# A two-layer transformer kernel: order of DVE's blocks, gate, prologue and PE loop

### Which function is being tuned?

```python
xn = _layernorm(x)
x = x + _L0_attn_ref(xn, u, v) + _L0_ffn_ref(xn, ...)     # layer 0
xn = _layernorm(x)
x = x + _L1_attn_ref(xn, ...) + _L1_ffn_ref(xn, ...)      # layer 1

def _L0_attn_ref(qz, u, v):               # 16 channels of 64, 8 pairs of channels per batch
    qz_u, qz_v = (qz @ u.T * SCALE), (qz @ v.T * SCALE)   # split to (b, c, s, 64)
    F  = einsum('bcsr,bctr->bcst', qz_u, qz_v)
    qh = sigmoid(F)
    v1 = einsum('bcst,bctr->bcsr', qh, qz_v)
    v2 = einsum('bcst,bcsr->bctr', qh, qz_u)
    return (v1 @ u + v2 @ v) * SCALE

def _L0_ffn_ref(X, Wr, Wqkv, Wo):         # 8 experts, each picks 64 tokens of a batch by its logits
    logits = sigmoid(einsum('bth,eh->bte', X, Wr))
    vals, I = top_k(logits, 64)
    # attention inside each expert's picked tokens, weighted by vals, scatter-added at I

def _L1_ffn_ref(x, w_gate, w_up, w_down): # hidden 384 = 3 tiles of 128
    h = silu(x @ wg.T) * (x @ wu.T)
    return h @ wd.T
# _L1_attn_ref: a causal linear attention with k, q, v of 64 and low-rank blocks (prefix sums over tokens)
```

### Which lines change?

Five edits. (1) In even halves DVE turns the blocks of the next pair ahead of emptying the half's sum, where it did so after. (2) The token-major rows of the first loop pair are made by PE transposes that ACT copies out, in place of DVE's block transpose and 16 DMAs. (3) The first gate and up tiles of layer 1's feed-forward stand in half 3 behind the values, in place of half 5. (4) In the prologue ACT normalises the odd batches with a shift and a scale, and PE works batches in pairs, with the logits of two batches in separate partitions. (5) PE runs batch 1 in straight code and then three rounds of two batches.

```diff
-FULL_STEPS = {1: [("back", 0)], 2: [("norm", 0)], 3: [("kq", 0), ("v", 0)], 12: [("down", 0)], 15: [("yo", 0), ("yo", 1)]}
-FULL_STEPS |= {h: [("gate", f), ("up", f)] for h, f in ((5, 0), (6, 1), (9, 2))}
+FULL_STEPS = {1: [("back", 0)], 2: [("norm", 0)], 3: [("kq", 0), ("v", 0), ("gate", 0), ("up", 0)], 12: [("down", 0)], 15: [("yo", 0), ("yo", 1)]}
+FULL_STEPS |= {h: [("gate", f), ("up", f)] for h, f in ((6, 1), (9, 2))}
...
 # SP
-            move_rows(E - 2, E // 2 - 1, 0)
-            move_tokens(0, 0, first_blocks)
-            move_rows(E - 1, E // 2 - 1, 1)
+            for par in range(2):
+                move_rows(E - 2 + par, E // 2 - 1, par)
...
 # DVE, prologue
             def part_rows(h):
                 dve.wait_ge(s_rstd, h + 1)
-                for n in range(h * X_PART, (h + 1) * X_PART):
-                    if n >= 2:
-                        dve.wait_ge(s_xT, n - 1)
-                    normalised(xn_g[:, n % 2], n, mv1[:, n, :, 0:1], rstd1[:, n].unsqueeze(2)).then_inc(s_xn, 1)
+                odd, even = h * X_PART + 1, h * X_PART
+                nc.vector.scalar_tensor_tensor(shift1[:, odd], mv1[:, odd, :, 0], -1.0, rstd1[:, odd], ALU.mult, ALU.mult)\
+                  .then_inc(s_shift, 1)
+                if h:
+                    dve.wait_ge(s_xT, even - 1)
+                normalised(xn_g[:, 0], even, mv1[:, even, :, 0:1], rstd1[:, even].unsqueeze(2)).then_inc(s_xn, 1)
...
 # DVE, before the halves
             prep_v(0, 1)
-            dve.wait_ge(s_prep_w, 1)
-            turn(0, 0, first_blocks)
             expert_rows(E - 1, 1, E // 2 - 1)
...
 # DVE, in each half
+                    if o == 0:
+                        if not some_before:
+                            for n in range(2):
+                                dve.wait_ge(s_ymv[n], 16 * E)
+                        turn(i, j)
                     evac_o(g, j, o, some_before)
                     for r in range(ROUNDS):
                         if second and Y_AT[r] == h:
                             add_y(r, i - 1)
-                    if o == 0:
-                        if not some_before:
-                            for n in range(2):
-                                dve.wait_ge(s_ymv[n], 16 * E)
-                        turn(i, j, later_blocks)
...
 # ACT, prologue
-            pairs(fori_of(act), transposed)
+            def odd_rows(n):
+                act.wait_ge(s_shift, n // 2 + 1)
+                if n >= 2:
+                    act.wait_ge(s_xT, n - 1)
+                for k in range(TB):
+                    ins = nc.scalar.activation(xn_g[:, 1, k], x_all[:, n, k], ACT.Identity, bias=shift1[:, n, k:k + 1],
+                                               scale=rstd1[:, n, k:k + 1])
+                ins.then_inc(s_xna, 1)
+
+            odd_rows(1)
+            for n in range(0, B, 2):
+                transposed(n, 0)
+                transposed(n + 1, 1)
+                if n + 3 < B:
+                    odd_rows(n + 3)
...
 # ACT, before the halves
+            def prep_tok(k, w, bk):
+                act.wait_ge(s_prep_full, prep_index(0, k) + 1)
+                copy(tok[:, 1, w].rearrange("p k c -> p (k c)"), bk[:]).then_inc(s_prep_free, 1)
...
+            prep_tok(3, 1, bank[2])
+            prep_tok(4, 0, bank[3])
...
 # PE, prologue
+            def logits(pair):
+                pe.wait_ge(s_xnT, 2 * pair + 2)
+                for g in range(2):
+                    ins = mm(bank[2][g * 64:g * 64 + 32], wr_b[:, pair * 32:pair * 32 + 32], xn1T[:, 2 * pair + g],
+                             pair == 0, pair == B // 2 - 1)
+                return ins
...
 # PE, before the halves
             probabilities_back(*last)
+            prep(0, 3, 1, 0, bank[2])
             attend(*last)
+            prep(0, 4, 1, 0, bank[3])
             expert_out(*last)
...
-            pe.wait_ge(s_prep_free, 6)
+            pe.wait_ge(s_prep_free, 8)
             iteration(0, True, False)
-            with pe.Fori(1, B) as i:
-                iteration(i, True, True)
+            iteration(1, True, True)
+            with pe.Fori(1, B // 2) as m:
+                for n in range(2):
+                    iteration(m * 2 + n, True, True)
             iteration(B, False, True)
```

More of the change, by code:

```diff
@@ L201, in prep_index, with moved_count @@
 def prep_index(g, k):
-    return g * 2 + 3 + k
+    return 3 + k if is_first(g) else g * 2 + 5 + k
+def moved_count(i, j):
+    return (i + (j > 0)) * MOVED
 def is_first(g):
@@ L231, in scatter_bank @@
         def scatter_bank(i):
-            return x_bank(("sc", 0), not isinstance(i, int))
+            return x_bank(("sc", 0), not (isinstance(i, int) and i == 0))
         x_all = sb("x_all", [P, B, TB, D])
@@ L250, in build @@
         mv_s, rstd_s, ve = sb("mv_s", [P, TB, 2]), sb("rstd_s", [P, TB]), sb("ve", [P, TB])
+        shift1 = sb("shift1", [P, B, TB])
         mv1, ve1, rstd1 = sb("mv1", [P, B, TB, 2]), sb("ve1", [P, B, TB]), sb("rstd1", [P, B, TB])
@@ L322, in build @@
         wr_w = take_upper(E)
-        wr_b = take_upper(B * (E * B + 1))
+        wr_b = take_upper(B // 2 * (E * B // 2 + 1))
         xn_g = take_upper(2, TB, D)
@@ L357, in build @@
         y_sb, tg = kmin, kexp
-        first_blocks = view(arena[:, at[0] - 6 * T:at[0] - 4 * T], (2, T))
         pc = [take(2, T), take(2, T)]
@@ L375, in build @@
         w_hl = [u_w_hl, sb("v_w_hl", [P, 2, PAIRS * D], F32R)]
-        later_blocks = sb("blocks", [P, 2, T])
+        blocks = sb("blocks", [P, 2, T])
         def th_of(un):
@@ L395, in build @@
         s_stats, s_rstd = sem("stats_ready"), sem("rstd_ready")
+        s_shift, s_xna = sem("shift_ready"), sem("odd_xn_ready")
         s_xn, s_xT, s_xnT = sem("xn_ready"), sem("xn_transposed"), sem("xn1T_ready")
@@ L550, in _, with move_tokens @@
             load_rows(0)
+            def move_tokens(i, j):
+                sp.wait_ge(s_turned, i * PAIRS + j)
+                for r in range(QUARTERS):
+                    for a in range(QUARTERS):
+                        sp.dma_start(tok[32 * r:32 * r + 32, (j + 1) % 2, :, :, 32 * a:32 * a + 32].rearrange("t w k c -> t (w k) c"),
+                                     blocks[32 * a:32 * a + 32].rearrange("t w (k r c) -> t (w k) r c", k=TB, r=QUARTERS)[:, :, r])\
+                          .then_inc(s_moved[j], 16)
             for j in range(1, PAIRS):
-                move_tokens(0, j, later_blocks)
+                move_tokens(0, j)
                 if j == 2:
@@ L558, in batch @@
                 for j in range(PAIRS):
-                    move_tokens(n, j, later_blocks)
+                    move_tokens(n, j)
                     if j == 1 and more:
@@ L692, in _ @@
             dve.wait_ge(s_first, 16 * len(first_consts))
-            nc.vector.tensor_copy(wr_b.rearrange("p (b s) -> p b s", b=B)[:, :, 0:E * B:B],
-                                  wr_w.unsqueeze(1).broadcast_to([P, B, E])).then_inc(s_wr, 1)
+            nc.vector.tensor_copy(wr_b.rearrange("p (b s) -> p b s", b=B // 2)[:, :, 0:E * B // 2:B // 2],
+                                  wr_w.unsqueeze(1).broadcast_to([P, B // 2, E])).then_inc(s_wr, 1)
             for h in range(1, X_PARTS):
@@ L727, in _ @@
             nc.vector.tensor_tensor(tk_rank, tk_pos, tk_mask, ALU.mult).then_inc(s_tk, 1)
-            rank_of, value_of = (rvT[:, a].rearrange("p k (e b) -> p k e b", e=E) for a in range(2))
+            rank_of, value_of = (rvT[:, a].rearrange("p k (g e b) -> p k g e b", g=2, e=E) for a in range(2))
             def low_rows(n, par):
@@ L740, in selections @@
                 return nc.vector.tensor_tensor(sels[par][:, blocks].rearrange("p k (e q) -> p k e q", e=E),
-                                               rank_of[:, blocks, :, n].unsqueeze(3).broadcast_to([P, blocks.stop - blocks.start, E, KSEL]),
+                                               rank_of[:, blocks, n % 2, :, n // 2].unsqueeze(3).broadcast_to([P, blocks.stop - blocks.start, E, KSEL]),
                                                iota1.unsqueeze(1).unsqueeze(1).broadcast_to([P, blocks.stop - blocks.start, E, KSEL]),
@@ L747, in _ @@
             for k in range(TB):
-                ins = nc.vector.tensor_copy(values_hl[:, :, k, 2:2 + E], value_of[:, k].rearrange("p e b -> p b e"))
+                ins = nc.vector.tensor_copy(values_hl[:, :, k, 2:2 + E].rearrange("p (b g) e -> p b g e", g=2),
+                                            value_of[:, k].rearrange("p g e b -> p b g e"))
             link(ins)
             for k in range(TB):
-                ins = nc.vector.tensor_tensor(values_hl[:, :, k, 2 + E:], value_of[:, k].rearrange("p e b -> p b e"),
-                                              values_hl[:, :, k, 2:2 + E], ALU.subtract)
+                ins = nc.vector.tensor_tensor(values_hl[:, :, k, 2 + E:].rearrange("p (b g) e -> p b g e", g=2),
+                                              value_of[:, k].rearrange("p g e b -> p b g e"),
```

(64 more changed lines are left out.)

### Where does the old version spend its time?

The page is one execution under the profiler, slowest core; times in us unless marked ns, Lnnn a source line. Parts: engine busy times, 40 slices in busy tenths (PEclk is TensorE's granted clock), DMA queues, the critical chain, the costliest instruction groups (busy, mean ns, idle before and its releaser), DMA issues.

```text
span 1466.6 us, 24503 instructions
## 1 busy us (share of the span) xinstructions
PE 1389.9 (95%) x7806; PEld 793.9 (54%) x7806; DVE 903.6 (62%) x1559; ACT 688.9 (47%) x1058; POOL 44.1 (3%) x41
## 2 busy tenths in 40 slices
PE   6999798899998999999999999999999999999968
PEld 3566444455564555555565555555655555555534
DVE  8868443366655665656655656556555666566657
ACT  3556344444443544454444543454544454454421
POOL 4000400000000000000000000000000000000000
PEclk9999899999999999999999999999999999999988
DMA  6012222112221212221112211221212111221110
GB/s 207 1 31 66 43 35 31 26 29 35 30 30 31 33 27 30 36 32 31 26 26 39 36 29 24 36 34 28 30 29 36 32 26 27 38 30 27 25 30 8
DMA packets 302620, 51.37 MB, mean 35 GB/s; under 512 B 280545, under 2 KB 300769, under 8 KB 302465
## 3 DMA queue, kind: packets, MB, share of 16 engines
q1 hardware_dynamic: 302128, 47.82, 19.4%
q0 software_dynamic: 336, 1.64, 0.3%
HBM read 11.64 MB, written 4.19 MB: 11 GB/s over the span
## 4 chain that ended last, share of the span: by engine, by line
issue 85%; DVE 1%; PE 1%; POOL 1%; ACT 0%; POOLq 0%; DVEq 0%
PE psum L1231 1%; DVE arena L917 0%; DVE arena L923 0%; DVE arena L915 0%; POOL u_w_hl L608 0%; POOL v_w_hl L608 0%; POOL rstd_s L623 0%; POOL up_hl L608 0%; DVE arena L939 0%; PE psum L1575 0%; DVE xn_s L663 0%; POOL u_w_hl L605 0%; POOL v_w_hl L605 0%; DVE x_all L932 0%; POOL up_hl L605 0%
## 5 line engine op out<-in xcount | busy, mean ns | idle before, releaser
L1172 ACT ACTIVATE arena<-psum 128x1024 f32<-128x1024 f32 x504 | 476.0, 1030 | 636.5 <-PE psum L1231 636.3
L1231 PE MATMUL psum<-arena 128*64 128x512 f32 x2016 | 466.0, 605 | 26.0 <-DMA arena<-blocks 14.6
L1231 PEld LDWEIGHTS psum<-arena 128*64 128x64 f32 x2016 | 135.0, 138 | 290.0 <-issue 244.7
L1231 PE MATMUL psum<-u_parts,v_parts 64*128 64x512 f32 x1536 | 199.5, 404 | 11.9 <-issue 11.2
L1231 PE MATMUL psum<-v_parts,u_parts 64*128 64x512 f32 (+1 forms) x1568 | 201.9, 397 | 0.0
L866 DVE TENSOR_SCALAR o_hl<-psum,sums 128x512 fp32r<-128x512 f32 x126 | 94.4, 749 | 162.1 <-PE psum L1231 162.1
L1231 PEld LDWEIGHTS psum<-u_parts,v_parts 64*128 64x128 f32 x1536 | 141.7, 187 | 93.1 <-issue 45.3
L1231 PEld LDWEIGHTS psum<-v_parts,u_parts 64*128 64x128 f32 (+1 forms) x1568 | 145.3, 184 | 81.5 <-issue 51.1
L868 DVE SCALAR_TENSOR_TENSOR o_hl<-psum,sums,o_hl 128x512 fp32r<-128x512 f32 x126 | 94.6, 751 | 4.5
L1121 ACT ACTIVATE arena<-psum 128x512 f32<-128x512 f32 x128 | 77.1, 625 | 18.5 <-PE psum L1231 18.5
L923 DVE TENSOR_TENSOR arena<-psum,arena 128x512 f32<-128x512 f32 x96 | 64.6, 689 | 33.7 <-PE psum L1231 31.7
(11 more groups left out here) (211 smaller groups left out, 1517.0 us busy)
## 6 DMA issues: line engine op xcount, KB each, us to landing
arena<-blocks SPq DMA_DIRECT2D x1008, 32.0 KB, 2.0
x_all<-in_x SPq DMA_DIRECT2D x4, 512.0 KB, 5.4
upper<-in_we SPq DMA_DIRECT2D x8, 256.0 KB, 2.7
expert_rows<-upper SPq DMA_DIRECT2D x16, 128.0 KB, 2.5
xn_s<-expert_rows SPq DMA_DIRECT2D x8, 256.0 KB, 2.9
out<-x_all SPq DMA_DIRECT2D x8, 256.0 KB, 2.5
arena<-in_e POOLq DMA_DIRECT2D x1, 896.0 KB, 5.7
arena<-in_wi POOLq DMA_DIRECT2D x1, 576.0 KB, 5.7
```

The costliest lines, as they stand in the source:

```text
L1172: nc.scalar.activation(th_of(un), psum[:, at:at + 2], ACT.Tanh, scale=0.5 * FACTOR_SCALE ** 2).then_inc(s_th, 2)
L1231: return nc.tensor.matmul(out, lhsT, rhs, start=start, stop=stop)
```

### What were the times without the change?

| what | value |
|---|---|
| time, median of 3 (lowest, highest) | 1463.75 us (1462.65, 1465.48) |
| profiled execution, its span | 1468.4 us, 1466.6 us |
| PE busy | 1389.9 us (95%) |
| DVE busy | 903.6 us (62%) |
| ACT busy | 688.9 us (47%) |
| DVE block transpose (L789), count, mean | 63, 1234 ns |
| DVE emptying of a sum (L866, L868), count, mean | 126 each, 749 and 751 ns |
| blocks DMA (SP), count, size, issue to landing | 1008, 32.0 KB, 2.0 us |
| granted PE clock over the span | 0.982 |

### What was expected?

PE, busy in 95% of the span, was taken to bound the kernel. Gains of 12, 3.5, 6, 4, 2.5 and 3 us sum to 31 us, less 5 us for delayed emptying: 26 us, so 1438 us, between 1428 and 1451 us.

### Did it help?

New time over old: 0.9842, so faster.

The changed kernel takes 1442.38 us (median of 4 runs, 1440.05 to 1442.57) against 1464.62 us (median of 4) for the kernel before. The ratio is 0.9842, with a 95% interval of 0.9825 to 0.986: 22.2 us faster, inside the forecast range. The profiled executions differ by more, 1466.6 us against 1440.1 us, as the profiled execution of the kernel before took 1468.4 us, nearly its longest. So stages read from the two traces add up to 26.5 us, and 4 us of that is spread between executions.

What follows compares the result with a forecast made beforehand.

Steps and rivals of the forecast that it cites:

- The mechanism put first: Weighted matmuls' 14.6 us wait for the blocks' DMAs: turning ahead of the emptying starts the DMAs sooner, 12 us gained.
- the gain of PE's loop: PE's loop turns: each costs 1.56 us with nothing waited for; four of seven go, 6 us gained.
- the price of the delayed emptying: DVE's even halves: the 1.24 us transpose delays the emptying; one half in eight pays 0.6 us, some 5 us in all.
- the slow stretches: PE shortly after a loop turn: 16 matmuls take 5.35 us against 3.65; shorter waits save 4 us of 7 x 1.7.
- the first pair: First pair's rows: of PE's one 5.5 us wait, 3.5 us gained after eight small transposes and waiting for ACT's copies.
- My idle time of 1.32 us: DVE before an even half's emptying: idle for 1.32 us, so most halves pay nothing for the transpose.
- The estimate of 0.6 us to spare: PE at a delayed emptying: about 0.6 us to spare, from 18 score matmuls at about 0.126 us less the emptying.
- The prologue: Prologue: DVE gives four batches' rows of 1.12 us to ACT; logits and top-k wait for that chain, 3 us gained.
- The first gate and up products: End of the kernel: gate and up matmuls fill PE's 2.7 us wait for the values' low part, 2.5 us gained.

### Why was the prediction right on the whole, and which steps failed?

The time was forecast at 1438 us and came at 1442.4 us. The mechanism put first was right, but two steps failed, and both made the gain smaller than forecast: the gain of PE's loop, and the price of the delayed emptying. That the sum still came within 4.4 us is in part luck, since the transposes' new place was worth more than counted: 7 us net of its price in the forecast (11 us if the slow stretches are put to it), 12.6 us measured alone and 16.7 us beside the other edits.

**The main cause is that DVE turns (transposes) the blocks ahead of the sums' emptying.** Alone in the kernel before it gave 12.6 us (1465.2 to 1452.6 us); put back behind the emptying in the changed kernel, it cost 16.7 us of the 22.2 (1442.4 to 1459.1 us). The mechanism was forecast rightly: in an even half DVE stands idle before the sum is complete, so the 16 DMAs start sooner, and the weighted matmuls of the next pair, which waited 14.6 us for them in 16 places, no longer wait. With the turn put back behind the emptying, the changed kernel waits for them 27.3 us in 29 places. The edits don't add up singly: the four others without this one gained 4.3 us (1463.4 to 1459.1 us), where the forecast summed them to 19 us with the slow stretches.

**The price of it was mis-sized.** I counted 5 us for the delayed emptying, with one half in eight paying 0.6 us. Two even halves of eight pay, 0.78 and 0.92 us each. Half 4 pays in all seven later batches, 5.4 us: layer 1's first scan over the tokens and the two products around it come down on DVE together with the next pair's preparation, and DVE works without a pause from 480.76 to 488.73 us. Half 0 pays in four batches, 3.7 us: DVE is late from its own loop turn, and PE has none there. Together with 3.5 us at the first pair, PE's waits for the emptying rose from 1.7 to 14.3 us. Against an allowance of 5 us that is 12.6 us. Putting the turn back behind the emptying in halves 0 and 4 of the later batches alone gained another 9.0 us (1433.4 us). My idle time of 1.32 us came from a half that has it (half 2); half 4 of the same batch in the kernel before had none, as its row shows:

```profile
506.27 0.74 DVE L866 TENSOR_SCALAR o_hl<-psum,sums 128x512 fp32r<-128x512 f32 x1
```

The estimate of 0.6 us to spare is also off by its own terms: 18 matmuls at 0.126 us less 1.5 us are 0.8 us.

**The step that failed is the loop's.** I took 6 us for four loop turns fewer and 4 us for slow stretches that shrink. The first number was a true gap on PE (the loop turns six times and not seven; two turns are left), and the waits on nothing did fall from 11.2 to 3.3 us. But with one batch a round again the changed kernel took 1443.1 us, only 0.8 us more. Behind the gap DVE is late too, and PE waited for it instead. In the kernel before with the blocks transposed ahead of the emptying, two batches a round even made it slower, from 1452.6 to 1460.3 us: each of its two loop turns showed two gaps, such as 1.73 and 2.06 us, and then a stretch at a granted clock of 0.57. The edit's worth depends on the build, and a gap was summed as if nothing stood behind it.

The slow stretches were counted from one row, as if each loop turn had 1.7 us of them. In the kernel before three of the six turns are followed by one: one in which 16 matmuls take 5.35 us in place of 3.65, and these two, where 24 such matmuls take 3.02 us elsewhere:

```profile
775.99 4.22 PE L1231 MATMUL psum<-u_parts,v_parts 64*128 64x512 f32 x24 [2.17 <-issue]
1254.35 4.61 PE L1231 MATMUL psum<-u_parts,v_parts 64*128 64x512 f32 x24 [2.02 <-issue]
```

The granted clock in the two is 0.68 and 0.63. The three cost 4.5 us together, and none is left in the changed kernel. But none shows either with the transposes' new place as the only edit, where PE makes all six turns. So the size of 4 us fits, and the loop edit is not what removed them; each kernel has one trace, so it may also be that executions differ.

**The first pair.** Making the first loop pair's token-major rows on PE and ACT, in place of DVE's transpose and 16 DMAs, was counted as 3.5 us. From the scores of half 2 to those of half 4 the traces show 24.3 us before (157.93 to 182.22) and 21.05 us after (153.84 to 174.89), 3.2 us. The 5.5 us wait for the DMAs went, but this part of the timeline after shows what took its place:

```profile
159.28 1.61 DVE L782 CAST u_parts<-arena 128x512 fp32r<-128x512 f32 x1 [4.04 <-ACT arena L1148]
...
160.57 2.55 POOL L614 TENSOR_TENSOR v_w_hl<-v_w,v_w_hl 128x1024 fp32r<-128x1024 f32 x1
160.92 2.74 DVE L783 TENSOR_TENSOR u_parts<-arena,u_parts 128x512 fp32r<-128x512 f32 x1
...
165.14 1.23 DVE L799 STREAM_TRANSPOSE blocks<-arena 128x1024 f32<-128x1024 f32 x1
...
167.84 1.65 PE L1264 MATMUL psum<-v_parts,u_parts 64*128 64x512 f32 x6 [3.50 <-DVE o_hl L876]
169.42 5.54 PE L1264 MATMUL psum<-arena 128*64 128x512 f32 x16
```

DVE's subtraction takes 2.74 us beside a POOL subtraction where it takes 0.69 us elsewhere. DVE falls behind, turns the blocks, and empties the sum 3.5 us too late for PE, whose next 16 matmuls then take 5.54 us in place of 3.65. The granted clock is 0.64 there, after the 3.5 us in which PE stood still. With the transpose behind the emptying this wait was 2.39 us, so the transpose ahead of it is a third of the wait and DVE's lateness the rest.

**The ends.** The prologue, in which ACT normalises half of the batches, was counted as 3 us. The first projection behind the logits starts at 24.89 us, where it started at 26.84 us, 2 us sooner; the whole stage to the first loop pair is 4.1 us shorter, though that place varies by 2 us between executions of kernels that are alike up to there (153.6 to 155.6 us). Over all traces it stands at 157.4 us on average in the three kernels with the old prologue and at 154.5 us in the five with the new one, which is the 3 us counted. The first gate and up products, moved behind the values, were counted as 2.5 us, and the end stage is 1.9 us shorter: the 2.7 us wait is gone. These three smaller edits (first pair, prologue, gate) were not run apart, so their shares come from the traces alone. Their sum was measured: the kernel before with only the transposes moved (1452.6 us) and the changed kernel with one batch a round (1443.1 us) differ in these three edits, by 9.4 us, or 7.7 us with each taken against the kernel before as timed beside it (1465.2 and 1463.4 us). The forecast for the three was 9 us.

### What carries over to other kernels?

When a transfer is late, look at what the engine that makes its source does ahead of it and how long that engine stood idle there; moving the transfer's source forward costs nothing where that engine is idle. Decide it place by place: here the move gained 16.7 us over the whole kernel and still lost 9 us in two of eight places, and one row of the timeline per place tells which. A gap on the busiest engine is worth its length only if the next thing which that engine waits for is ready early enough, so look one wait further before summing. And read the places of a wait from all its rows: one row of each kind gave a slow stretch that half of the turns lack, and an idle time that half 4 lacks.

### What did the runs show of the hardware?

At a PE loop turn PE stood idle for 1.2 to 2.2 us with nothing awaited, and at a DVE loop turn DVE for 2.4 to 2.9 us. The same source of the loop with two batches a round showed one gap in one kernel (1.77 us) and two in another (1.73 and 2.06 us, with five matmuls between them). Where the loop's code lies may decide this; it wasn't tested. The Trainium skill, "Advanced Engine Details and Errata", section "ISA Cache", says that an engine's instructions are cached in lines of 256 instructions. A gap on entering a line that isn't held would fit this; no run here isolates it.

DVE's 128x512 subtraction of two SBUF operands took 2.74 us beside a POOL subtraction of 2.55 us, and 0.69 us alone; a DVE cast of 128x512 took 1.61 us beside another POOL subtraction and 0.43 us alone. The Trainium skill, "SBUF — State Buffer", section "Who interferes with whom", says that DVE and GpSimd share one pair of ports under an exclusive lock, and that a DVE instruction with two SBUF inputs contends with a GpSimd instruction that reads SBUF. The trace agrees: the 2.74 us instruction started 0.35 us after POOL's and ended 0.54 us after it, as if it had done nearly all of its 0.69 us of work once POOL was done.
